# Joining key blocks of an attention into 512-column steps, regrouping LoRA's products, and moving evacuations ahead of exponentials

### What is the reference?

```python
xn = layernorm(x)
# global: causal, keys and values through a latent of 256; then local: window of 256, on the sum
s = xn + global_latent_attn(rmsnorm(xn, norm1_w), g_wq, g_kv_down, g_k_up, g_v_up, g_wo)
s = s + local_gqa_attn(rmsnorm(s, norm2_w), l_wq, l_wk, l_wv, l_wo)
# both attentions: 16 heads of 64, 4 key heads, rope, then q and k normalised
# probs = softmax(where(mask, q @ k.T / 8, -1e30)); out = (probs @ v) @ wo
def qat_lora_linear(x, W, b, A, B):       # A: 16 x in, B: out x 16
    Wq = fake_quant_weight(W)             # 8 bits, one scale: round(W / scale) * scale
    return x @ Wq.T + b + 2.0 * (x @ A.T) @ B.T
g = silu(qat_lora_linear(gelu(qat_lora_linear(xn, W_fc, ...)), W_proj, ...))
out = x + s * g
```

### What was edited?

`blocks` becomes `steps`: two key blocks that see different queries can share one step, each in its own columns of the 512. A global unit has 4 sp + 3 steps per pair where it had 4 sp + 4; a local unit has 3 where it had 6 (4 for the first span), and in all there are 768 steps where there were 992. Units with 24 steps run one step in three ticks (`PACE`). Row sums of a step whose blocks keep their columns are taken by one matmul per head. The first values of a pair come 4 ticks after the last of the pair before instead of 3. In a `cor` piece the four turns of the bank come first, the first of them with `start`, and LoRA's four products follow. On ScalarE the evacuations of a tick come before its exponential. The 64 weight tiles are spread differently over units 7 to 15, and some earliest ticks move.

```diff
-def blocks(a, sp):
-    out = []
-    for kc in range(0 if a == 0 else max(4 * sp - 2, 0), 4 * sp + 4):
-        r = kc - 4 * sp
-        q0 = max(0, 128 * r)
-        q1 = 512 if a == 0 else min(512, 128 * r + 384)
...
+def steps(a, sp):
+    d = 4 * sp
+    if a == 0:
+        out = [([(kc, 0, 512, 0)], []) for kc in range(d)]
+        out.append(([(d, 0, 512, 0)], [("c", 0)]))
+        out.append(([(d + 1, 128, 512, 128), (d + 3, 0, 128, 384)], [("c", 128), ("c", 0)]))
+        out.append(([(d + 2, 256, 512, 256)], [("c", 256)]))
+        return out
+    out = [([(d, 0, 384, 0), (d + 3, 384, 512, 384)], [("c", 0), ("w", 256), ("c", 384)]),
+           ([(d + 1, 128, 512, 128)], [("c", 128), ("w", 384)]),
+           ([(d + 2, 256, 512, 256)], [("c", 256)])]
+    if sp > 0:
+        out[1][0].append((d - 2, 0, 128, 0))
+        out[1][1].append(("w", 0))
+        out[2][0].append((d - 1, 0, 256, 0))
+        out[2][1].append(("w", 128))
     return out
...
+PACE = {c: 3 if STEPS[c] == 24 else 1 for c in CORES}
+TICKS = {c: STEPS[c] * PACE[c] or EMPTY[c] for c in CORES}
...
-    _t = TICK[_n] + 2
-        _t = max(_t, V_TICK[-1] + (3 if _s[6] else 0))
+    _t = TICK[_n] + 2 * PACE[_s[0]]
+        _t = max(_t, V_TICK[-1] + (4 if _s[4] else 0))
...
-QUANT = {7: 8, 8: 1, 9: 8, 10: 8, 11: 8, 12: 4, 13: 9, 14: 9, 15: 9}
+QUANT = {7: 10, 8: 5, 9: 6, 10: 7, 11: 6, 12: 7, 13: 6, 14: 6, 15: 11}
...
-            early = DONE[("kv",) + pc[1:]] + (6 if pc[0] == "qt" else 7)
+            early = DONE[("kv",) + pc[1:]] + 7
         elif pc[0] == "o":
-            early = T0[_c] + 5
+            early = V_TICK[N0[_c] - 1 if _c < 16 else N_STEPS - 1] + 4
...
+            b = bank(fbank(pc))
             for j in range(4):
                 k = 4 * half + j
-                dst = bank(fbank(pc))[:, 128 * j:128 * (j + 1)]
-                t.matmul(dst, qw_i[:, 128 * k:128 * (k + 1)], id_bf, start=True, stop=False)
+                t.matmul(b[:, 128 * j:128 * (j + 1)], qw_i[:, 128 * k:128 * (k + 1)], id_bf, start=(j == 0), stop=False)
                 yield
+            for j in range(4):
+                k = 4 * half + j
+                dst = b[:, 128 * j:128 * (j + 1)]
                 if i < 32:
                     ins = t.matmul(dst, a_fc[:, 128 * k:128 * (k + 1)], bT_fc[:, 128 * i:128 * (i + 1)],
-                                   start=False, stop=True)
+                                   start=False, stop=(j == 3))
...
-            for h in range(2):
-                i = t.matmul(bank(2 * (n % 2) + h)[:, q0:q1],
+            for kc, s0, s1, q0 in parts:
+                for h in range(2):
+                    i = t.matmul(bank(2 * (n % 2) + h)[:, s0:s1],
...
-            parts = [(q0, 384), (384, 512)] if UNITS[u][1] == 1 and kc % 4 == 1 and q1 == 512 else [(q0, q1)]
-            for c0, c1 in parts:
+            for j, (kc, s0, s1, q0) in enumerate(parts):
                 for h in range(2):
-                    t.matmul(bank(4)[64 * h:64 * h + 64, c0:c1], vb[u // 4 % 2][:, kc, p // 4, 64 * h:64 * h + 64],
-                             ptb[n % N_PT][:, h, c0:c1], start=first, stop=last)
+                    t.matmul(bank(4)[64 * h:64 * h + 64, q0:q0 + s1 - s0],
+                             vb[u // 4 % 2][:, kc, p // 4, 64 * h:64 * h + 64], ptb[n % N_PT][:, h, s0:s1],
+                             start=(first and j == 0), stop=(last and j == len(parts) - 1))
+            sums = [(s0, s1, q0) for _, s0, s1, q0 in parts]
+            if all(q0 == s0 for s0, s1, q0 in sums):
+                s0, s1 = width(n)
+                sums = [(s0, s1, s0)]
+            for j, (s0, s1, q0) in enumerate(sums):
                 for h in range(2):
-                    i = t.matmul(bank(5)[64 * h:64 * h + 64, c0:c1], ones_bf, ptb[n % N_PT][:, h, c0:c1],
-                                 start=first, stop=last)
+                    i = t.matmul(bank(5)[64 * h:64 * h + 64, q0:q0 + s1 - s0], ones_bf, ptb[n % N_PT][:, h, s0:s1],
+                                 start=(first and j == 0), stop=(last and j == len(sums) - 1))
...
-                if n < N0[c] + STEPS[c]:
-                    exponent(n)
-                for it in agenda("ACT", tick):
-                    item(*it)
+                todo = agenda("ACT", tick)
+                for it in todo:
+                    if it in SLOT:
+                        item(*it)
+                if tick in STEP_AT:
+                    exponent(STEP_AT[tick])
+                for it in todo:
+                    if it not in SLOT:
+                        item(*it)
```

More of the change, by code:

```diff
@@ L61 @@
 EMPTY = {-1: 64, 16: 24}
-STEPS = {c: 8 * len(blocks(*UNITS[c][1:])) if 0 <= c < 16 else 0 for c in CORES}
-TICKS = {c: STEPS[c] or EMPTY[c] for c in CORES}
+STEPS = {c: 8 * len(steps(*UNITS[c][1:])) if 0 <= c < 16 else 0 for c in CORES}
+PACE = {c: 3 if STEPS[c] == 24 else 1 for c in CORES}
+TICKS = {c: STEPS[c] * PACE[c] or EMPTY[c] for c in CORES}
 T0, N0 = {}, {}
@@ L70, with width @@
 T_END, N_STEPS = _t + 12, _n
-STEP = []
+STEP, TICK = [], []
 for _c in range(16):
-    _bl = blocks(*UNITS[_c][1:])
+    _bl = steps(*UNITS[_c][1:])
     for _p in range(8):
-        for _i, (_kc, _q0, _q1, _tri) in enumerate(_bl):
-            STEP.append((_c, _p, _kc, _q0, _q1, _tri, _i == 0, _i == len(_bl) - 1))
+        for _i, (_parts, _tri) in enumerate(_bl):
+            TICK.append(T0[_c] + PACE[_c] * (len(STEP) - N0[_c]))
+            STEP.append((_c, _p, _parts, _tri, _i == 0, _i == len(_bl) - 1))
+STEP_AT = {_t: _n for _n, _t in enumerate(TICK)}
 MASKS = [0]
 for _s in STEP:
-    MASKS.append(MASKS[-1] + (1 if _s[5] else 0))
-TICK = [T0[_s[0]] + _n - N0[_s[0]] for _n, _s in enumerate(STEP)]
-PAIR_END = [_n for _n, _s in enumerate(STEP) if _s[7]]
+    MASKS.append(MASKS[-1] + (1 if _s[3] else 0))
+PAIR_END = [_n for _n, _s in enumerate(STEP) if _s[5]]
+def width(n):
+    parts = STEP[n][2]
+    return min(p[1] for p in parts), max(p[2] for p in parts)
+V_TICK, VALUES = [], {}
+for _n, _s in enumerate(STEP):
+    _t = TICK[_n] + 2 * PACE[_s[0]]
+    if _n > 0:
+        _t = max(_t, V_TICK[-1] + (4 if _s[4] else 0))
+    while len(VALUES.get(_t, [])) >= 2:
+        _t += 1
+    V_TICK.append(_t)
+    VALUES.setdefault(_t, []).append(_n)
+N_PT = 8
 N_Q = 64
-QUANT = {7: 8, 8: 1, 9: 8, 10: 8, 11: 8, 12: 4, 13: 9, 14: 9, 15: 9}
+QUANT = {7: 10, 8: 5, 9: 6, 10: 7, 11: 6, 12: 7, 13: 6, 14: 6, 15: 11}
 CHUNKS = {-1: [(0, _c) for _c in range(8)], 0: [(0, _c) for _c in range(8, 12)],
@@ L219, in at @@
     AGENDA[engine].setdefault(tick, []).append(item)
-V_TICK, VALUES = [], {}
-for _n, _s in enumerate(STEP):
-    _t = TICK[_n] + 2
-    if _n > 0:
-        _t = max(_t, V_TICK[-1] + (3 if _s[6] else 0))
[L229 to L233, removed]
 for _P, _e in enumerate(PAIR_END):
@@ L239 @@
 for _n, _s in enumerate(STEP):
-    if _s[5]:
+    if _s[3]:
         at("POOL", TICK[_n] + 1, "mask", _n)
@@ L276 @@
     at("SP", T0[15] + 2 + 8 * _i, "f_load", _i)
-at("POOL", T0[8] + 20, "wo2")
+at("POOL", DONE[("o", 7, 3, 1)] + 1, "wo2")
 for _i in range(N_Q):
@@ L431, in build_program @@
     qw_i = take(1024)
-    qw_o = [take(1024) for _ in range(2)]
     assert top[0] <= r_end
     top[0] = r_end
+    qw_o = [take(1024) for _ in range(2)]
+    r_end = top[0]
     bT_fc, a_fc = take(4096, rows=(0, 16)), take(1024, rows=(0, 16))
@@ L712, in scores @@
         def scores(n):
-            u, p, kc, q0, q1, tri, first, last = STEP[n]
+            u, p, parts, tri, first, last = STEP[n]
             if n == N0[u]:
@@ L719, in scores @@
                 t.wait_ge(exp_set, n - 1)
-            for h in range(2):
-                i = t.matmul(bank(2 * (n % 2) + h)[:, q0:q1],
-                             k1f[u // 4 % 2][64 * h:64 * h + 64, p // 4, 128 * kc:128 * (kc + 1)],
-                             q1f[u % 2][64 * h:64 * h + 64, p, q0:q1], start=True, stop=True)
+            for kc, s0, s1, q0 in parts:
+                for h in range(2):
+                    i = t.matmul(bank(2 * (n % 2) + h)[:, s0:s1],
+                                 k1f[u // 4 % 2][64 * h:64 * h + 64, p // 4, 128 * kc:128 * (kc + 1)],
+                                 q1f[u % 2][64 * h:64 * h + 64, p, q0:q0 + s1 - s0], start=True, stop=True)
             i.then_inc(qk_ps, 1)
         def values(n):
-            u, p, kc, q0, q1, tri, first, last = STEP[n]
+            u, p, parts, tri, first, last = STEP[n]
             if tri:
@@ L754, in pe_program @@
             for tick in range(T0[c], T0[c] + TICKS[c]):
-                n = N0[c] + tick - T0[c]
-                if n < N0[c] + STEPS[c]:
-                    scores(n)
+                if tick in STEP_AT:
+                    scores(STEP_AT[tick])
                 for _ in EMIT.get(tick, []):
@@ L803, in exponent @@
         def exponent(n):
-            u, p, kc, q0, q1, tri, first, last = STEP[n]
+            q0, q1 = width(n)
             s_.wait_ge(qk_ps, n + 1)
@@ L1245, in item @@
                 n = arg[0]
```

(2 more changed lines are left out.)

### What does the profiler show before the change?

How to read it: one execution, slowest core, us unless ns; L and a number is a source line. 1 busy time by engine, 2 the same in 40 slices (tenths; PEclk the granted TensorE clock), 3 DMA queues, 4 the chain that set the end, 5 groups by cost and what they waited for, 6 DMA issues and landing times.

```text
span 3139.9 us, 47197 instructions; the slowest of 8 cores (3111.7 to 3139.9 us)
## 1 busy us (share of the span) xinstructions
PE 2638.7 (84%) x15190; PEld 1122.4 (36%) x15344; DVE 1245.8 (40%) x1863; ACT 1367.3 (44%) x2091; POOL 600.2 (19%) x977
## 2 busy tenths in 40 slices
PE   0467888888778888878888888888999999999997
PEld 0122322223322223333434444333444444444443
DVE  5775556656676623264434443431010111011011
ACT  1035666665457666634444444445322322321331
POOL 0011100001111102234444434445100000000000
PEclk9868989899889998887887878777899999999999
DMA  5111222332335431141222212225531121122111
GB/s 144 71 71 58 78 88 88 135 102 87 115 132 161 133 87 40 55 107 66 90 75 75 89 61 88 68 80 167 170 125 47 51 81 47 47 67 64 34 51 47
DMA packets 122828, 270.09 MB, mean 86 GB/s; under 512 B 21520, under 2 KB 28176, under 8 KB 122592
## 3 DMA queue, kind: packets, MB, share of 16 engines
q1 hardware_dynamic: 106000, 215.15, 21.1%
q0 software_dynamic: 13952, 46.14, 5.0%
q10 hardware_dynamic: 2640, 5.77, 0.7%
HBM read 192.57 MB, written 78.64 MB: 86 GB/s over the span
## 4 chain that ended last, share of the span: by engine, by line
PE 68%; DVE 11%; issue 10%; ACT 6%; DMA 2%; ACTq 1%; DVEq 0%; POOL 0%; SPq 0%; POOLq 0%
PE ps L789 14%; PE ps L776 14%; PE ps L625 8%; PE ps L740 7%; PE ps L721 6%; PE ps L570 6%; PE ps L743 4%; PE ps L671 2%; PE ps L594 2%; ACT arena L808 2%; ACT arena L818 1%; ACT arena L821 1%; PE ps L674 1%; ACT arena L866 1%; DVE arena L1052 1%
## 5 line engine op out<-in xcount | busy, mean ns | idle before, releaser
L808 ACT ACTIVATE arena<-ps 128x1024 bf16<-128x1024 f32 (+3 forms) x992 | 774.8, 791 | 841.2 <-PE ps L721 837.6
L1251 POOL TENSOR_SCALAR_AFFINE_SELECT arena<-arena 128x256 bf16<-128x256 bf16 x512 | 247.1, 484 | 1468.8 <-ACT arena L808 1466.5
L776 PE MATMUL ps<-arena 128*128 128x512 bf16 x2048 | 443.3, 379 | 0.0
L789 PE MATMUL ps<-arena 128*128 128x512 bf16 x2048 | 443.3, 379 | 0.0
L740 PE MATMUL ps<-arena 128*64 128x512 bf16 (+3 forms) x2112 | 373.2, 357 | 50.2 <-DVE arena L1029 39.1
L625 PE MATMUL ps<-arena 128*128 128x512 bf16 x931 | 322.0, 468 | 81.0 <-ACT arena L866 30.4
L721 PE MATMUL ps<-arena 64*128 64x512 bf16 (+3 forms) x1984 | 353.0, 353 | 27.8 <-ACT arena L808 22.2
L743 PE MATMUL ps<-arena 128*64 128x512 bf16 (+3 forms) x2112 | 352.5, 342 | 0.0
L1225 DVE SCALAR_TENSOR_TENSOR arena<-ps,arena 128x512 f32<-128x512 f32 x64 | 44.3, 692 | 717.8 <-PE ps L789 717.8
L570 PE MATMUL ps<-arena 128*128 128x512 bf16 x963 | 292.4, 416 | 41.4 <-ACT arena L866 11.7
L789 PEld LDWEIGHTS ps<-arena 128*128 128x128 bf16 x2048 | 200.4, 98 | 241.6
(11 more groups left out here) (106 smaller groups left out, 2576.6 us busy)
## 6 DMA issues: line engine op xcount, KB each, us to landing
arena<-W_fc SPq DMA_DIRECT2D x64, 512.0 KB, 3.9
arena<-W_proj SPq DMA_DIRECT2D x64, 512.0 KB, 4.6
arena<-x SPq DMA_DIRECT2D x32, 512.0 KB, 3.9
arena<-xnT SPq DMA_DIRECT2D x16, 1024.0 KB, 5.6
wqT<-arena SPq DMA_DIRECT2D x64, 256.0 KB, 2.1
arena<-x POOLq DMA_DIRECT2D x32, 512.0 KB, 4.8
out<-arena POOLq DMA_DIRECT2D x32, 512.0 KB, 5.5
xnd<-arena SPq DMA_DIRECT2D x32, 256.0 KB, 2.1
```

The lines of the kernel that those rows point to most:

```text
L776: i = t.matmul(bank(fk % 4), wfcT[:, fk, k, :], fx[sp % 2][:, :, k, :], start=(k == 0), stop=(k == 7))
L789: i = t.matmul(bank(4 + n % 4), h2[:, fk, 128 * tci:128 * (tci + 1)], wpjT[:, 4 * half:4 * half + 4, fk // 8, fk % 8, :], start=(fk == 0), ...
L808: s_.activation(ptb[n % N_PT][:, :, q0:q1], ps[:, 1024 * (n % 2):1024 * (n % 2 + 1)].rearrange("p (h q) -> p h q", h=2)[:, :, q0:q1], AF.E ...
L1251: i = p.affine_select(out=ap, in_=ap, pattern=[[0, 2], [1, 128]], compare_op=ALU.is_ge, fill=0.0, base=0, channel_multiplier=-1)
```

### What were the times without the change?

| what | before |
|---|---|
| time, median of 3 runs | 3140.93 us (3128.86 to 3152.03) |
| profiled execution, its own time | 3141.58 us |
| span of the slowest core in it | 3139.9 us (cores: 3111.7 to 3139.9) |
| TensorE matmul busy | 2638.7 us (84%) |
| ScalarE busy | 1367.3 us (44%) |
| VectorE busy | 1245.8 us (40%) |
| GpSimd busy | 600.2 us (19%) |
| mean granted TensorE clock, core 2 | 0.890 |
| mean granted clock, 1300 to 2150 us | 0.80 |
| TensorE busy in each 100 us from 2300 to 3100 us (feed-forward) | 100 us, clock 1.00 |

### What was expected?

TensorE was taken to bound the stretch from 1300 to 2150 us. Row sums, grouping (75 us) and shorter waits (45 us) sum to 180 us; less some 15, this gives 2975 us, range 2905 to 3060.

### Did it help?

New time over old: 0.966, so faster.

The changed kernel takes 3032.41 us (median, 3030.34 to 3038.82) against 3140.68 us: a ratio of 0.966, with a 95% interval of 0.962 to 0.970, or 108 us less. That lies in the forecast range, and is 57 us short of the 166 us that the likeliest case promised.

What follows compares the result with a forecast made beforehand.

Steps and rivals of the forecast that it cites:

- the likeliest case: Whole kernel: predicted to take 2975 us, with a chance of 0.91 of being faster by over 1%.
- Merged row sums take 59 us off TensorE's path: Local attention: fewer, wider row-sum matmuls save 50 us over 48 pairs and some 9 us in the first local stretch.
- correction of about 15 us for shorter ticks: Local stretches: some 15 us taken off the gain, as 72 shorter ticks replace 48 and tile chains get less time per tick.
- the way to 3160 us: Rival, local tiles: late rope chain and roundings make TensorE wait 5 us at each of 32, clock 0.7; slower 0.03.
- Grouping saves 0.6 us in each of 128 halves, 75 us: Weight correction: grouping turns and LoRA products four and four saves about 0.6 us per half, 75 us in all.
- Evacuations ahead of the exponentials bring 25 us: ScalarE's order: evacuating corrected weights first removes half of 50 us of TensorE waits, part of a 45 us term.
- One more tick before a pair's first values halves the 39 us for the multiply: Pair starts: one more tick removes half of TensorE's 39.1 us wait for the reciprocal's multiply, part of the 45 us.
- The exponentials saved: ScalarE: fewer exponentials save its time only, off the path, with no gain counted.

### Why was the prediction right in sign and range, and where it was off?

**The main cause.** The gain comes from two of the three parts, the order on ScalarE and the grouping of LoRA's products with the turns of a weight bank; the joined steps work against it, taken with what came with them: three ticks per step in the units of 24 steps (the pace), one more tick before a pair's first values (the gap), the new spread of the weight tiles and some later earliest ticks. With the order undone alone the kernel takes 3094.96 us instead of 3032.41, with the grouping undone alone 3093.77 us, and with both undone about 3164 us, which is 0.7% slower than the 3141 us before. With both kept and the old steps of one key block each, it takes 2958.85 us.

| kernel | joined steps and what came with them | grouping | order | ratio to before |
|---|---|---|---|---|
| before | no | no | no | 1 |
| | no | yes | no | 0.972 |
| | no | no | yes | 0.960 |
| | no | yes | yes | 0.943 |
| | yes | no | no | 1.007 |
| | yes | yes | no | 0.985 |
| | yes | no | yes | 0.985 |
| the change | yes | yes | yes | 0.966 |

**"Merged row sums take 59 us off TensorE's path": this step failed.** It was priced by busy time over count, form by form (124 ns for a matmul of 128 columns, 204 for one of 512), and by that count it nearly came true: the row sums' groups add up to 368 us before (183 + 76 + 59 + 50) and 322 us after (255.5 + 28.3 + 23.4 + 14.8), and the values' fell by another 26 us. But that count holds the overlap with the neighbouring matmuls twice, and the short ones overlap most. From start to next start a row sum of 128 columns cost 79 ns and one of 512 columns 158 ns before, and all row sums together took 261 us before and 246 us after, 15 us less.

The time didn't follow either. Two kernels that differ in the joined steps and what came with them alone took 2958.85 us (old steps) and 3032.41 us (joined). From the first to the second, TensorE in the local stage (units 8 to 15, the local attention with most of the weight correction, from about 1300 us to the feed-forward part) goes from 5064 matmuls, 645 us busy at a clock of 0.89 and 108 us idle, to 4457 matmuls, 665 us busy at 0.84 and 168 us idle. Weighted by the clock granted at each matmul, the busy time is 574 and 553 us. So only some 21 us of work at the full clock went, and 60 us of idle time and a lower clock came in. Start to next start, the largest piece that went is not the row sums (71 to 69 us in the stage) but the scores (86 to 69 us), for which the forecast had no term; the query and output projections, whose matmuls are as many as before, went from 271 to 302 us.

**Where that idle time sits.** The correction of about 15 us for shorter ticks named the right danger and was far too small. So did the way to 3160 us that the prediction gave as its rival, late rope chains of VectorE and late roundings of GpSimd: the joined steps without the other two parts took about 3164 us, at a clock of 0.79 in the stage where the rival had 0.7. In the changed kernel TensorE waits 83 us ahead of the first turn of a weight bank: 28 us for VectorE's copies of turned queries, 24 us for its evacuation of the output projection, 18 us for GpSimd's rounding. With the old steps and both other parts these waits are 22 us. Putting the old table of weight tiles per unit back brings 27 us of the 74 (3005.02 us), so the new spread is one cause; the waits ahead of the first turn are 53 us with it undone. The remaining 46 us are idle time too (160 against 108 us in the local stage). That the scores and values of a step fall into the same one of three ticks isn't the reason as far as a shift tells: with the values one tick later the kernel stayed at about 3033 us. Whether it is the three-tick pace against VectorE's rope chain, the joined masks on GpSimd, the larger gap at a pair's start or the moved earliest ticks, no run separates, and it stays open.

**"Grouping saves 0.6 us in each of 128 halves, 75 us": right mechanism and right size.** A half is the piece of four turns and four products that shares one bank. From start to next start its matmuls took 177 us before and 103 us in the changed kernel, 74 us less, or 0.58 us in each half. (By busy time over count it would be 125 us, 245 to 120, since alternating matmuls overlap.) The time fell by 88 us with the old steps and by 61 us in the changed kernel. The trace also shows the cause. At the full granted clock a turn or product followed by one with operands of as many rows starts the next after 56 ns; where 128 and 16 rows change, it takes 147 to 162 ns, and it does so both where the next matmul adds onto the same columns and where it writes others. So it is the change of rows that costs, about 100 ns each, and not the second write to the same place: eight changes in a half before, two after. The Trainium skill says under "TensorEngine Tiling (Array Packing)", Key Properties, that a change of tiling mode, not merely of tile, drains TensorE. The trace agrees with it if operands of 16 rows count as another mode, which no run here shows.

**"Evacuations ahead of the exponentials bring 25 us": right mechanism, sized far too low.** It brings 127 us on the kernel before (3013.36 us) and 63 us in the changed one. The forecast took half of 50 us of TensorE's waits for ScalarE's evacuation of corrected weights. That counted two of the four kinds of pieces that wait for it, one of them only from 1300 to 2150 us; over the whole run all four wait 76 us. In the local stage of the kernel with the order alone TensorE's waits for these evacuations fell from 67 to 4 us and its idle time by 51 us (132 to 81), since the evacuation no longer stands behind an exponential. What the forecast had no term for is the clock: the same 5065 matmuls took 718 us instead of 787, with the granted clock at 0.89 instead of 0.79. These 69 us are more than the 51 us of idle time. The Trainium skill states in "Perfetto Trace Analysis", Matmul Optimizations, that TensorE scales its power with utilization, so that matmuls should run back to back. For this pair the trace agrees, by its granted clock; but idle share alone doesn't set the clock in it, for with the order alone and in the kernel before the stage was idle for 10% and 14% at 0.89 and 0.79, while grouping alone left it idle for 19% at 0.86.

**"One more tick before a pair's first values halves the 39 us for the multiply": came true, and was cancelled.** That wait is 19 us after the change. But TensorE's waits for exponentials rose from 22 to 53 us. They are 49 us with ScalarE's old order on the joined steps, and 20 us with the new order on the old steps, so the joined steps' schedule brought them. Unit 7, where the first weights are corrected, gained 22 us; units 0 to 6 together took 3 us more than before.

**The exponentials saved** (1367 to 1345 us of ScalarE's time) were rightly put off the path: the kernels with a quarter fewer exponentials are the slower ones of each pair in the table.

In sum: 59 + 75 + 45 - 15, about 165 us, was forecast. Measured one after another, from the kernel before to the changed one, they are 88 us for the grouping, about 94 us more for the order on top of it (3053 to 2959 us), and 74 us given back by the joined steps and what came with them: 108 us. That the range held is in part luck, since two errors had opposite signs. Had the order brought the 25 us forecast for it, the kernel would by these steps have ended near 3100 us, outside the range.

### What carries over to other kernels?

A static schedule that a change of tick length or work per tick is laid over has to be judged by its new waits, not by the instructions that it saves: here joined steps took 576 matmuls away and, with the pace and the spread of tiles that came with them, made the kernel 74 us slower. A short matmul is priced from its start to the start of the next, since busy time over count holds each overlap twice; by that count the row sums gave 46 us, and from start to start 15. An evacuation that frees one of two banks for the engine that sets the end belongs ahead of work whose result is only needed some ticks later, and the gain can be larger than the wait, if the busy engine's clock rises with it. Change such parts one at a time; three parts together showed 3.4%, and hid that two of them were worth 5.7%.

### What did the hardware show that was not expected?

- TensorE's granted clock in one stage with the same matmuls was 0.79 with ScalarE's old order and 0.89 with the new one, and with the old order and grouped products 0.86. 132, 81 and 163 us of the stage were idle in the three, so busy share alone doesn't order them. Nor does the alternation of 128 and 16 rows: both the 0.79 and the 0.89 are of kernels that have it.
- Between matmuls of 128 columns at the full granted clock, 56 ns pass from start to start when their operands have as many rows, and 147 to 162 ns when 128 and 16 rows change. At half the clock it is 106 and 214 to 246 ns.
- Work that leaves TensorE needn't show in its busy time: between the two kernels with the grouping and the old order, 611 matmuls of up to 512 columns left the local stage, and its busy time went from 674.19 to 672.21 us, while the granted clock fell from 0.86 to 0.83.
